# Attention with the keys of the scores on partitions, maxima from a rough tile of the next head, and sums through DRAM

**Trace summary.** One profiled execution on the slowest core, in us unless ns is written; L12 is line 12 of the kernel. 1 busy time (PEld: TensorE's weight loads), 2 busy tenths in 40 slices (PEclk: granted clock), 3 DMA queues, 4 the chain that ended last, 5 costly groups with the idle time before them and its releaser, 6 DMA issues.

```text
span 3914.5 us, 58823 instructions
## 1 busy us (share of the span) xinstructions
PE 3794.2 (97%) x22688; PEld 3315.4 (85%) x22688; DVE 2644.7 (68%) x3247; ACT 2307.1 (59%) x3250; POOL 2435.5 (62%) x1073
## 2 busy tenths in 40 slices
PE   6998899999999999999999999999999999999998
PEld 5887788888888888888888888888888888888887
DVE  6777666766666666767666666667666666666663
ACT  5666665656555565655655556655565555655552
POOL 3666566665666656666566665666656666666663
PEclk9999899999999999999999999999999999999999
DMA  3222322323223232232322324232232323322225
GB/s 110 88 82 98 117 76 86 123 97 121 76 97 127 81 129 90 84 130 79 122 95 95 114 79 140 87 108 97 101 115 95 114 79 105 124 84 103 81 69 192
DMA packets 175028, 400.27 MB, mean 102 GB/s; under 512 B 18976, under 2 KB 28320, under 8 KB 174752
## 3 DMA queue, kind: packets, MB, share of 16 engines
q1 hardware_dynamic: 174752, 396.51, 29.3%
HBM read 302.07 MB, written 94.37 MB: 101 GB/s over the span
## 4 chain that ended last, share of the span: by engine, by line
PE 89%; DVE 3%; ACT 3%; issue 2%; DMA 1%; SPq 1%; POOL 0%; ACTq 0%; DVEq 0%
PE ps_c L728 30%; PE ps_t L810 16%; PE ps_o L828 9%; PE ps_o L823 8%; PE ps_s L793 8%; PE ps_s L791 8%; PE ps_c L747 8%; PE ps_s L800 1%; DVE nmx L638 1%; DMA xs<-x_dram 1%; PE ps_s L766 1%; ACT xh L478 1%; DVE xl L574 1%; ACT work L531 0%; ACT xs L467 0%
## 5 line engine op out<-in xcount | busy, mean ns | idle before, releaser
L440 POOL TENSOR_SCALAR work<-work,rcp 128x1024 f32<-128x1024 f32 x768 | 2186.1, 2851 | 570.5 <-DVE rcp L656 552.2
L526 ACT ACTIVATE ph<-ps_t 128x1024 fp32r<-128x1024 f32 x768 | 788.6, 1027 | 1035.9 <-PE ps_t L810 1035.5
L638 DVE TENSOR_REDUCE nmx<-ps_s 128x1 f32<-128x1024 f32 x768 | 938.9, 1223 | 505.2 <-PE ps_s L793 495.1
L652 DVE TENSOR_TENSOR pl<-ps_t,ph 128x1024 fp32r<-128x1024 f32 x768 | 939.6, 1223 | 364.6 <-ACT ph L526 358.6
L531 ACT ACTIVATE work<-ps_s,nmx 128x1024 f32<-128x1024 f32 x768 | 855.2, 1114 | 190.5 <-DVE nmx L638 190.4
L810 PE MATMUL ps_t<-ident,work 128*128 128x128 f32 x6144 | 802.1, 274 | 50.1 <-DVE pl L652 29.7
L810 PEld LDWEIGHTS ps_t<-ident,work 128*128 128x128 f32 x6144 | 715.5, 141 | 155.0 <-POOL work L440 41.1
L417 POOL CAST ka<-ka 64x512 fp32r<-64x512 f32 x192 | 119.0, 620 | 692.3 <-ACT ka L487 692.3
L823 PE MATMUL ps_o<-ph,v 128*128 128x256 f32 x3072 | 464.2, 294 | 30.7 <-DVE work L675 16.6
L793 PE MATMUL ps_s<-kl,qa 128*128 128x512 f32 x1536 | 480.0, 394 | 0.0
L791 PE MATMUL ps_s<-ka,qa 128*128 128x512 f32 x1536 | 478.7, 393 | 0.4 <-DVE v L645 0.4
(11 more groups left out here) (126 smaller groups left out, 3952.7 us busy)
## 6 DMA issues: line engine op xcount, KB each, us to landing
w_h<-wo_hi_scratch SPq DMA_DIRECT2D x86, 384.0 KB, 3.2
w_l<-wo_lo_scratch SPq DMA_DIRECT2D x86, 384.0 KB, 3.9
wqk_h<-w_hi_scratch SPq DMA_DIRECT2D x84, 384.0 KB, 3.0
wqk_l<-w_lo_scratch SPq DMA_DIRECT2D x84, 384.0 KB, 3.6
o_scratch<-oh SPq DMA_DIRECT2D x96, 256.0 KB, 2.0
o_scratch<-ol SPq DMA_DIRECT2D x96, 256.0 KB, 2.4
work<-x_dram SPq DMA_DIRECT2D x88, 256.0 KB, 4.9
out_dram<-work SPq DMA_DIRECT2D x88, 256.0 KB, 2.2
```

The lines of the kernel that those rows point to most:

```text
L440: nc.gpsimd.tensor_scalar(t, t, rcp[:, k:k + 1], None, ALU.mult).then_inc(p_norm, 1)
L526: nc.scalar.activation(ph[:, u // 2 % 2, :, u % 2 * P:(u % 2 + 1) * P], ps_t[:].rearrange("p (t q) -> p t q", q=P), ACT.Copy).then_inc(p_h ...
L638: nc.vector.tensor_reduce(nmx[:, s % 4:s % 4 + 1], ps_s[s % 2][:], AX_X, ALU.max, negate=True).then_inc(max_done, 1)
L652: nc.vector.tensor_tensor(pl[:, u // 2 % 2, :, cols], ps_t[:].rearrange("p (t q) -> p t q", q=P), ph[:, u // 2 % 2, :, cols].bitcast(F32), ...
```

**Old kernel.**

| what | value |
|---|---|
| time, median of 3 runs (lowest, highest) | 3918.08 us (3914.22, 3924.83) |
| profiled execution, its time | 3916.29 us |
| profiled execution, its span | 3914.5 us |
| TensorE matmul busy | 3794.2 us, 97% |
| VectorE busy | 2644.7 us, 68% |
| GpSimd busy | 2435.5 us, 62% |
| ScalarE busy | 2307.1 us, 59% |
| share of the chain that ended last: TensorE, VectorE, ScalarE | 89%, 3%, 3% |
| mean granted clock of TensorE | 0.99 |
| DMA | 400.27 MB, mean 102 GB/s |

**Computes.**

```python
xn  = group_norm(x, 32 groups)               # per batch and group
qkv = tokens(xn) @ in_proj_w.T + in_proj_b   # 1024 tokens x 768 -> 3 x 768
scores = q @ k.T / sqrt(64)                  # 12 heads of 64 channels, 1024 x 1024 each
attn   = softmax(scores, axis=-1)
out    = (attn @ v) @ out_proj_w.T + out_proj_b
return x + out
```

**Modification.** The tile of scores now has 128 keys on the partitions and 1024 queries along the row, so that the exponential gives p as the product with v needs it, and nothing is turned. The maximum of a query is then taken over partitions, so it comes from elsewhere: for each head, eight rough tiles (queries on partitions, one product in place of two) are made during the steps of the head before; VectorE reduces them, the maxima go to DRAM and come back as one row, and the row enters the scores as a 65th row of the second product (against a row of ones). VectorE adds the eight tiles of p of a head into one; eight matmuls with a column of ones give the denominators; their inverses go through DRAM and come back spread over 64 partitions, and VectorE multiplies the head's output with them. The subtraction that gives the low part of p moves from VectorE to GpSimd. There is one PSUM buffer for the scores in place of two, one for the rough tiles, one of 1024 columns for the values, and two for the projections. The order of the projections, the order of the DMAs and the last output projection (six PSUM banks in place of three) are changed to suit.

```diff
@@ SyncE
+            def turn_max(hd):
+                sp.wait_ge(max_done, KT * (hd + 1))
+                sp.dma_start(max_dram[hd % 2], nmx[:, hd % 2, :]).then_inc(max_out, 16)
+                sp.wait_ge(max_out, 16 * (hd + 1))
+                sp.dma_start(qb[D:D + 1, hd % 2, :].bitcast(F32), max_dram[hd % 2].rearrange("(o p) t -> o (p t)", o=1)).then_inc(max_in, 16)
+            def spread_rcp(hd):
+                sp.wait_ge(den_inv, hd + 1)
+                sp.dma_start(inv_dram[hd % 2], dinv[:, hd % 2, :]).then_inc(inv_out, 16)
+                sp.wait_ge(inv_out, 16 * (hd + 1))
+                row = inv_dram[hd % 2].rearrange("(o p) t -> o (p t)", o=1).broadcast_to([D, S])
+                first = D * (hd % 2)
+                sp.dma_start(rcp[first:first + D, :, :].rearrange("p i s -> p (i s)"), row).then_inc(rcp_in, 16)
...
@@ GpSimd
-                    nc.gpsimd.tensor_scalar(t, t, rcp[:, k:k + 1], None, ALU.mult).then_inc(p_norm, 1)
+                pool.wait_ge(p_hi, s + 1)
+                pool.wait_ge(p_sum, added(s))
+                wait(pool, pv, s - 1)
+                nc.gpsimd.tensor_tensor(pl[:, s % 2, :], p_f[:, s % 2, :], ph[:, s % PH, :].bitcast(F32), ALU.subtract).then_inc(p_lo, 1)
...
@@ ScalarE
-                    nc.scalar.activation(ph[:, u // 2 % 2, :, u % 2 * P:(u % 2 + 1) * P],
-                                         ps_t[:].rearrange("p (t q) -> p t q", q=P), ACT.Copy).then_inc(p_hi, 1)
...
+                    act.wait_ge(scores, s + 1)
+                    wait(act, p_lo, s - 1)
+                    wait(act, p_sum, added(s - 1 if s % KT == 2 else s - 2))
+                    nc.scalar.activation(p_f[:, s % 2, :], ps_s[:], ACT.Exp).then_inc(p_exp, 1)
+                    act.wait_ge(p_exp, s + 1)
+                    wait(act, pv, s - 2)
+                    nc.scalar.activation(ph[:, s % PH, :], p_f[:, s % 2, :], ACT.Copy).then_inc(p_hi, 1)
...
@@ VectorE
+                maxes = MAXES.get(t, ()) if hd + 1 < HEADS else ()
+                if maxes:
+                    maximum(hd + 1, maxes[0], ps_m)
...
+                    nc.vector.tensor_tensor(sums[:], p_f[:, (s - 1) % 2, :] if t == 1 else sums[:], p_f[:, s % 2, :],
+                                            ALU.add).then_inc(p_sum, 1)
+                if len(maxes) > 1:
+                    maximum(hd + 1, maxes[1], ps_m)
...
+                if hd and t == 4:
+                    dve.wait_ge(rcp_in, 16 * hd)
+                    dve.wait_ge(o_added, hd)
+                    nc.vector.tensor_tensor(o_rows, o_rows, rcp[first:first + D, :, :].rearrange("p i s -> p (i s)"),
+                                            ALU.mult).then_inc(o_norm, 1)
...
@@ TensorE
+            def max_tile(hd, m, bank):
...
+                for i in range(NH):
+                    last = nc.tensor.matmul(bank[:, half_of(i)], qa[:, h, m::KT], ka[:, h, half_of(i)], start=True, stop=True)
+                last.then_inc(max_ready, 1)
+            def next_max(hd, m):
+                pe.wait_ge(max_done, KT * hd + m)
+                max_tile(hd, m, ps_m)
...
+            def values(u):
+                n, h, t = u // STEPS, u // KT % 2, u % KT
+                pe.wait_ge(p_hi, u + 1)
...
+                for i in range(NH):
+                    nc.tensor.matmul(ps_o[:, half_of(i)], v[:, n % 2, t, h, :], ph[:, u % PH, half_of(i)], start=(t == 0), stop=False)
+                pe.wait_ge(p_lo, u + 1)
+                for i in range(NH):
+                    last = nc.tensor.matmul(ps_o[:, half_of(i)], v[:, n % 2, t, h, :], pl[:, u % 2, half_of(i)], start=False,
+                                            stop=(t == KT - 1))
+                last.then_inc(pv, 1)
...
-                    wait(pe, p_exp, s - 1)
+                    wait(pe, p_exp, s)
                     if t == 0:
+                        pe.wait_ge(max_in, 16 * (hd + 1))
                     rows = slice(t * P, (t + 1) * P)
                     for i in range(NH):
-                        nc.tensor.matmul(ps_s[s % 2][:, half_of(i)], qa[:, h, rows], ka[:, h, half_of(i)], start=True, stop=False)
+                        nc.tensor.matmul(ps_s[:, half_of(i)], ka[:, h, rows], qa[:, h, half_of(i)], start=True, stop=False)
                     for i in range(NH):
-                        last = nc.tensor.matmul(ps_s[s % 2][:, half_of(i)], qa[:, h, rows], kl[:, h, half_of(i)],
+                        last = nc.tensor.matmul(ps_s[:, half_of(i)], kb[0:D + 1, h, rows], qb[0:D + 1, h, half_of(i)],
                                                 start=False, stop=True)
                     last.then_inc(scores, 1)
...
-                        last = nc.tensor.transpose(ps_t[:, k * P:(k + 1) * P], p_f[:, u % PF, k * P:(k + 1) * P], ident[:])
...
+                if t == 2:
...
+                    if c:
+                        run_chain(c, js)
+                    if maxes:
+                        next_max(hd + 1, maxes[0])
+                    values(s - LAG)
+                else:
+                    if maxes:
+                        next_max(hd + 1, maxes[0])
+                    if s >= LAG:
+                        values(s - LAG)
+                    if c:
+                        run_chain(c, js[0:1])
+                    if len(maxes) > 1:
+                        next_max(hd + 1, maxes[1])
+                    if c:
+                        run_chain(c, js[1:])
+                if hd and t == 0:
...
+                    wait(pe, den_inv, hd - 1)
+                    pe.wait_ge(p_sum, (KT - 1) * hd)
+                    for m in range(KT):
+                        last = nc.tensor.matmul(ps_c[1][:, m:m + 1], sums[:, m::KT], ones[:], start=True, stop=True)
+                    last.then_inc(den_done, 1)
```

More of the change, by code:

```diff
@@ L47, in half_of @@
         return slice(i * HALF, (i + 1) * HALF)
-    chains = [("qk", 0, 0, 0), ("qk", 0, 0, 1), ("v", 0, 0, 0), ("v", 0, 0, 1)]
     slots = {}
+    chains = [("qk", 0, 0, 0), ("qk", 0, 0, 1), ("v", 0, 0, 0), ("v", 0, 0, 1), ("qk", 0, 1, 0)]
     for n in range(N):
         b, pair = divmod(n, PAIRS)
[L55 to L59, removed]
+        outs = [("out", b - 1, *divmod(2 * pair + e, CT)) if b else None for e in range(2)]
+        vs = [("v", n + 1, 0, i) if n + 1 < N else None for i in range(2)]
+        mid, late = (outs, vs) if pair == PAIRS - 1 else (vs, outs)
+        more = n + 1 < N
+        slots[n] = [("qk", n, 1, 1), *mid, more and ("qk", n + 1, 0, 0) or None, more and ("qk", n + 1, 0, 1) or None, *late,
+                    more and ("qk", n + 1, 1, 0) or None]
+        chains += [c for c in slots[n] if c]
@@ L60, in conv_attention_kernel @@
     chains += [("out", B - 1, *divmod(c, CT)) for c in range(OUTS)]
     number = {c: k for k, c in enumerate(chains)}
-    units = [("qk", 0, 0), ("v", 0, 0), ("qk", 0, 1)]
+    bank_of = {c: (0, 1, 0, 1, 1)[k] for k, c in enumerate(chains[0:5])}
+    ends = {c: -1 for c in chains[0:5]}
+    for n in range(N):
+        for e, c in enumerate(slots[n]):
+            if c:
+                bank_of[c] = e % 2
+                ends[c] = STEPS * n + 2 * e + 1
+    nth = {}
+    for kind in ("qk", "v", "out"):
+        nth.update({c: k + 1 for k, c in enumerate([c for c in chains if c[0] == kind])})
@@ new lines, in out_chain, with turn_step @@
+    def out_chain(b, c):
+        return ("out", b, *divmod(c, CT))
+    w2_loads = []
+    for n in range(PAIRS - 1, N):
+        b, pair = divmod(n, PAIRS)
+        if pair < PAIRS - 1:
+            w2_loads.append(out_chain(b - 1, 2 * pair + 1))
+        elif n + 1 < N:
+            w2_loads.append(("v", n + 1))
+        if b and pair == PAIRS - 2:
+            w2_loads.append(out_chain(b - 1, 2 * PAIRS - 1))
+        elif n + 2 < N:
+            w2_loads.append(("v", n + 2))
+    def turn_step(n):
+        return 14 if n % PAIRS == PAIRS - 1 else 6
@@ L73, in conv_attention_kernel, with unit_of, added @@
+    def unit_of(s):
+        n, g = divmod(s, STEPS)
+        return unit_no.get(UNIT_STEPS[g](n)) if g in UNIT_STEPS and n < PAIRS else None
+    def added(s):
+        return s // KT * (KT - 1) + s % KT if s >= 0 else 0
     with ExitStack() as ctx:
@@ L121, in conv_attention_kernel @@
         minus_half = sb("minus_half", [P, 1])
[L123 to L126, removed]
+        ps_s = ps("ps_s", [P, S])
+        ps_m = ps("ps_m", [P, S])
+        ps_o = ps("ps_o", [P, S])
+        ps_c = [ps(f"ps_c{i}", [P, HALF]) for i in range(2)]
         consts_in = sem("consts_in")
@@ L143, in conv_attention_kernel @@
         o_in = sem("o_in")
-        tail_in = sem("tail_in")
+        tail_w_in = sem("tail_w_in")
+        tail_o_in = sem("tail_o_in")
+        tail_x_in = [sem(f"tail_x_in{i}") for i in range(2)]
+        max_out = sem("max_out")
+        max_in = sem("max_in")
+        inv_out = sem("inv_out")
+        rcp_in = sem("rcp_in")
         stats_done = sem("stats_done")
@@ L296, in store @@
                 b, half, j = o[1:]
```

(209 more changed lines are left out.)

495 lines of the change are left out of this document (214 added, 281 removed).

**After the run.** Run time went up by 13.7%.

The kernel takes 4456.03 us (median of 4 runs, 4454.08 to 4466.18) against 3918.61 us before: ratio 1.1375, 95% interval 1.1352 to 1.1399. It is slower by 537 us.

The account below looks back on a forecast made before the run. TensorE was taken as the bound: -0.79, -0.13, +0.45 and +0.10 us make -0.37 per step, times 768 -284 us; with some 15 us for the first head, about 3650; plus 110 of waits, 3760 us predicted, range 3660 to 3890.

Parts of the forecast that it names:

- TensorE bounds the kernel, and the transposes go.: TensorE, busy 97% of the span, sets the time over 768 steps; removing eight transposes of p saves 0.79 us per step.
- priced as the transposes, 0.1 us each: Denominators: each head's eight one-column matmuls with new 128x128 weights cost 0.1 us each, adding 0.10 us per step.
- the granted clock of before, 0.99: TensorE's granted clock in the profile before the change, stated beside its 97% busy time; no change of it was priced.
- about 5 us against 4.4: Steps where two maxima, a sum and the output's rescaling coincide: VectorE needs about 5 us against 4.4, so TensorE waits.
- 110 us for all waits: Allowance for TensorE's waits on VectorE and on the maxima's DMAs: about 1.1 us for each of 96 heads.
- The maxima's trip through DRAM: Per head, two successive DMAs behind 2.0 us transfers, needed within about two steps; first head's maxima and trip some 15 us.
- The strongest way to the other side: At every head the queue or VectorE holds TensorE over 3 us more, 300 us in all, ending near 3950 us; slower 0.16.

**Why the prediction was wrong.**

It forecast 3760 us (3660 to 3890) and the kernel took 4456, 696 us more. The main cause is the denominators: eight one-column matmuls for each head (96 heads), and what they do to TensorE's clock. With seven of the eight left out the kernel took 4041.64 us, 414 us less. The second cause is VectorE's lag behind GpSimd's new subtraction: with half of that left out as well the kernel took 3808.29 us, another 233 us less.

- **TensorE bounds the kernel, and the transposes go.** TensorE's own work was right: in an undisturbed step scores, rough tile (the one for the maxima) and values start 0.94, 0.48 and 0.93 us apart, against a forecast of 0.91, 0.45 and 0.91. That is 0.08 us more, some 60 us over 768 steps if all were as this one; the saving of the transposes exists and is lost elsewhere. That TensorE alone sets the pace did not hold: its share of the chain that ended last fell from 89% to 56%, and VectorE's rose from 3% to 25%.
- **"priced as the transposes, 0.1 us each", eight a head: 77 us in all.** This step failed. Each float32 matmul is issued as two instructions, each with its own weight load, so a head has 16. Each takes 0.225 us, since the weights are every eighth column of the sums (a weight load of 333 ns): 16 x 0.225 x 96 = 346 us. With neighbouring columns, all else alike, they took 0.107 us each and the kernel 4168.26 us, 288 us less, 181 of them in these instructions themselves. The price per instruction of the transposes would then have held, and only the number would have been off.
- **The clock was left out.** The forecast named the granted clock of before, 0.99, and took it as given. While the thin matmuls run TensorE shows as busy, and right after 90 of the 96 runs of them the granted clock is 0.50, the 1.2 GHz level: for example from 2028.90 to 2032.30 us of the trace, with matmul pairs 0.86 us apart in place of 0.47. The mean fell to 0.940. With 16 matmuls of 512 columns in their place, of the same length, the mean was 0.986 and the time 4323.12 us, 133 us less, although TensorE's idle time rose by 49 us.
- **"about 5 us against 4.4", 110 us for all waits.** The place was right, the size was not. The step missed that VectorE's operations on two SBUF inputs would run beside GpSimd's new subtraction and end only behind it: the rescaling of a head's output took 2.46 us in place of 1.22, and 111 of the 672 sums of p 2.62 us. TensorE waited 160.7 us for the maxima at the rough tiles. With one denominator matmul of eight, halving the subtraction took the kernel from 4041.64 to 3808.29 us, and halving the maxima's rows instead took it to 3856.27 us. Either way it falls below the kernel before; the two figures are not to be added, since both shorten the same lag.
- **A wait that the forecast did not name** is that for GpSimd's copies of k ahead of a head's first rough tile: 33.5 us with the change, and 73.9 us with one denominator matmul of eight. It grew as TensorE got faster, while the wait for the maxima stayed (157.7 us).
- **The maxima's trip through DRAM.** The fear was too large: TensorE waited for their row 26.7 us, in 22 places. The trips are mostly hidden.
- **The strongest way to the other side** named the queue or VectorE, 300 us, and 3950 us. The side was right, but the cause was half of it: VectorE counted, the queue did not, and the denominators were not suspected.

What stays open: of the 282 us between the forecast and the run with one denominator matmul (4042 us), the half subtraction gives back 233, and how much of that is the collision on SBUF and how much GpSimd's own earlier end was not separated. Whether the clock falls for the length of the thin run or for its slow weight loads was not separated either. What is lost in waits that the trace names "issue", where the profile shows nothing that was waited for (166.0 us ahead of the rough tiles' weight loads), was not taken apart. Every run below the kernel before leaves out part of the work, so none shows that the change can be made to pay; the fastest that keeps all of it, with neighbouring weight columns and so its denominators in another order, took 4168.26 us.

**What to carry to other kernels.**

A matmul is not priced by its columns alone: count the instructions that its type makes of it, and look at how its weights lie in memory before taking a price from a neighbour. A run of one-column matmuls can cost twice, by itself and by the clock of the wide matmuls after it, though the profile shows the engine as busy: here a run of 3.60 us did, and one of 1.71 us with faster weight loads hardly did. When work moves to GpSimd, see which of VectorE's operations with two SBUF inputs will run beside it, and price those as if they stood in line.

**What the runs showed of the hardware that was not expected.**

- A weight load of 128 float32 columns took 335 ns (median) with a step of 32 bytes and 192 ns with neighbouring columns. The rough tiles read every eighth column too, and their weight loads have a mean of 326 ns, but there 512 columns hide it: a pair starts 0.48 us after the one before.
- One-column matmuls in a row for 3.60 us were followed by a granted clock of 0.50 in 90 of 96 places; 16 matmuls of 512 columns over 3.63 us in none. Thin matmuls over 1.71 us, with the faster weight loads, were followed by it in 3, and the mean clock was 0.979, against 0.940.
- VectorE's 64x1024 product of two SBUF tiles took 1.22 us without GpSimd's subtraction beside it and 2.47 us (mean of 95) with it, while maxima from PSUM took 1.22 us either way. Products and sums that began during a subtraction ended 1.08 us behind it, with a subtraction of 2.4 us and with one of 1.3 us.
